# A decoder layer on one core: cross-attention in float32 on 32-row and 32-column tiles, feed forward with one rescale

## The chip, the cores and the metric

The kernel runs on one core of a Trainium2 chip. The metric is the device time of one execution in microseconds (us). Five engines work side by side, each through its own list of instructions: TensorE (PE; its weight loads are listed apart as PEld), VectorE (DVE), ScalarE (ACT), GpSimd (POOL) and SyncE (SP), which issues the transfers. They wait for one another on semaphores.

## The reference

There are 64 sequences of 128 tokens by 256 features, in float32. Three sublayers follow one another, each with a residual and a layer norm behind it:

```
x = layernorm(x + self_attention(x))          # 16 heads of 64
x = layernorm(x + cross_attention(x, ctx))    # 16 heads of 16
x = layernorm(x + feed_forward(x))            # 256 -> 704 -> 256

cross_attention:  q = x @ Wq.T;  k = ctx @ Wk.T;  v = ctx @ Wv.T       # per head of 16
                  q, k = rope(rms_norm(q) * w_q), rope(rms_norm(k) * w_k)
                  softmax(q k^T / 4) v, then @ Wo.T
feed_forward:     fp4_linear(silu(fp4_linear(x, gate)) * fp4_linear(x, up), down)
fp4_linear(x, w): both operands, in blocks of 16 along the last axis:
                  scale = max(|block|) / 6;  q = nearest of 0 .5 1 1.5 2 3 4 6 with sign;  q * scale
                  then x @ w.T
```

## The kernel before

The three sublayers are three functions, `self_attention` (lines 76 to 513, not touched), `cross_attention` (516 to 1062) and `feed_forward` (1130 to 1621). Each is a block of its own: the engines meet at its end before the next begins, and x passes from one to the next through DRAM. In each block every engine has a function with the whole order of its work written by hand; `every_group` runs its inner function `group` over 16 groups of four sequences (the first and last group unrolled, the rest a loop). "Batch n" is one sequence. Within `group` the work on neighbouring batches is interleaved: the scores of batch n, the rest of batch n - 1, the projections of batch n + 2 and so on. So the order in `group` and the semaphores decide everything; there is no scheduler.

**How products are made.** TensorE takes float32 operands in two ways. As float32r it makes one pass at reduced precision; a full product then needs a split of each operand into a high part (a rounded copy) and a low part (the rest) and three products, hi·hi, lo·hi and hi·lo: `split_matmuls` (lines 38 to 40). As plain float32 one product does, and the trace holds two TensorE records for it.

**Cross-attention before, per batch.** `transpose_in` (L665) transposes x and the context, ACT copies the high part, DVE subtracts for the low part. `project` makes q (256 columns) and k, v (512 columns) by split products. ACT brings q and k to SBUF (`keep_qk`, L785). DVE sums squares (L863 to L867) and makes a first guess of the root (L49), POOL refines it. DVE and POOL turn q and k by the rotation (L875, L1013, L881), `finish_q` (DVE, L890) and `finish_k` (POOL, L1027) scale them, TensorE transposes them (L684), and `split_qk` makes high and low parts, for k four times, each masked to one of four heads (ACT L798, DVE L897). `scores` (L694) is called twice per batch, for eight heads each: three split products of 512 columns on each half of 64 rows. DVE takes the negated maximum (L905), ACT the exponentials (L810), TensorE transposes the probabilities (L702) and ACT copies them out (L816). `weigh` (L711) is called twice: for each of eight heads the transposed probabilities are the stationary operand, 128 by 128, and v with a column of ones is the moving one, 17 columns; the 17th gives the sum. `normalise_o` (DVE: a reciprocal of 16 columns, L938, and a multiplication, L940), a transpose, a split, `project_out` by split products, and the layer norm follow.

**Feed forward before, per batch.** x is quantised four batches at a time (`qx`: a scale per block of 16, its reciprocal, a division on POOL, the rounding on ACT and DVE). `rescale` on POOL (L1125) multiplies the grid values by the scale twice, by a high and by a low part of it, which `split_scales` (DVE, L1090 and L1092) has made. TensorE transposes both parts (L1290), ACT copies them (`keep_xt`), and `gate_up` makes 18 split products. `hidden` on DVE multiplies by the silu, takes block maxima (L1072), the scale (L1079), the reciprocal (L1081, L1083) and splits the scale; POOL divides (L1097), ACT and DVE round (L1104, L1113, L1119), POOL rescales twice (L1125), TensorE transposes twelve times (L1310), ACT copies (`keep_ht`, L1369), and `down` makes 18 split products (lines 38 to 40, into `f_d_bank`). DVE adds the residual (L1478). Before the loop the weights are quantised and transposed in the same way.

Of the kernel before, what the change touches and what calls it, by code (L numbers as in the profile page):

```python
# [515 lines left out]
def cross_attention(nc, x_dram, ctx_dram, wqt_dram, wkt_dram, wvt_dram, wot_dram, q_norm_dram, k_norm_dram,  # L516
                    rope_dram, ident_dram, out_dram):


# [9 lines left out]
    VC = HD + 1  # L529
    NV = 4  # L530
    assert S == P and D == 2 * P and HEADS == 16

    with ExitStack() as ctx:
# [6 lines left out]
        def sem(name):  # L540
            return ctx.enter_context(nc.semaphore("c_" + name))

        stage = sb("stage", [P, 4, KC, D])
        wq_hi, wq_lo = sb("wq_hi", [P, KC, D], F32R), sb("wq_lo", [P, KC, D], F32R)
        wkv_hi, wkv_lo = sb("wkv_hi", [P, KC, 2 * D], F32R), sb("wkv_lo", [P, KC, 2 * D], F32R)
        wo_hi, wo_lo = sb("wo_hi", [P, KC, D], F32R), sb("wo_lo", [P, KC, D], F32R)
# [11 lines left out]
        head_mask = sb("head_mask", [P, NV])  # L558
        qt_hi, qt_lo = sb("qt_hi", [P, 2, D], F32R), sb("qt_lo", [P, 2, D], F32R)
        kt_hi, kt_lo = sb("kt_hi", [P, 2, KC, NV, P], F32R), sb("kt_lo", [P, 2, KC, NV, P], F32R)  # L560
        v = sb("v", [P, GB, HEADS, VC])
        probs = sb("probs", [P, 2, NV, P])
        pt = sb("pt", [P, KC, 2, NV, P])
        neg_max = sb("neg_max", [P, 2, NV])
        rsum = sb("rsum", [P, HEADS])
        o_norm = sb("o_norm", [P, D])
        ot_hi, ot_lo = sb("ot_hi", [P, KC, P], F32R), sb("ot_lo", [P, KC, P], F32R)
        y = sb("y", [P, GB, D])
        stats, mv = sb("stats", [P, 6]), sb("mv", [P, 2])
        var, rstd, var_h, var_t = (sb(name, [P, 1]) for name in ("var", "rstd", "var_h", "var_t"))  # L570

        s_bank = [bank("s_bank0"), bank("s_bank1")]
        t_bank = [bank("t_bank0"), bank("t_bank1")]
        m_bank = [bank(f"m_bank{i}") for i in range(4)]

        loaded, res_loaded, stored = ([sem(f"{name}{b}") for b in range(GB)] for name in ("loaded", "res_loaded", "stored"))
        w_loaded, const_loaded, rope_loaded = sem("w_loaded"), sem("const_loaded"), sem("rope_loaded")
        w_hi_ready, w_lo_ready = sem("w_hi_ready"), sem("w_lo_ready")
        consts_ready = sem("consts_ready")
        rope_ready = sem("rope_ready")  # L580

        xt_done, qkv_done, qk_done = sem("xt_done"), sem("qkv_done"), sem("qk_done")
        s_done = sem("s_done")
        t_done = [sem("t_done0"), sem("t_done1")]
        pv_done, ot_done, wo_done = sem("pv_done"), sem("ot_done"), sem("wo_done")

        xt_hi_ready, qk_kept, qk_hi_ready, ot_hi_ready = sem("xt_hi_ready"), sem("qk_kept"), sem("qk_hi_ready"), sem("ot_hi_ready")
        v_kept = sem("v_kept")
        probs_ready = [sem("probs_ready0"), sem("probs_ready1")]
        pt_ready = [sem("pt_ready0"), sem("pt_ready1")]  # L590

        xt_lo_ready, ms_ready, ot_lo_ready = sem("xt_lo_ready"), sem("ms_ready"), sem("ot_lo_ready")
        qk_lo_ready = sem("qk_lo_ready")
# [16 lines left out]
        def _(sp):  # L610
            def load(n, b):
                sp.dma_start(x_in[:, b, :], x_dram[n]).then_inc(loaded[b], 16)
                sp.dma_start(ctx_in[:, b, :], ctx_dram[n]).then_inc(loaded[b], 16)

            def load_residual(n, b):
                sp.dma_start(x_res[:, b, :], x_dram[n]).then_inc(res_loaded[b], 16)

            for b in range(GB):
                sp.sem_inc(stored[b], 16)
            sp.dma_start(ident[:, :], ident_dram).then_inc(const_loaded, 16)  # L620
            load(0, 0)
            for i, (src, _, _) in enumerate(weights):
                sp.dma_start(stage[:, i, :, :], src.rearrange("(c p) n -> p c n", p=P)).then_inc(w_loaded, 16)
# [150 lines left out]
        def _(act):  # L774
# [44 lines left out]
            def group(g, first, last_group):  # L819
                for b in range(GB):  # L820
# [11 lines left out]
                    if next2:  # L832
                        keep_v(b + 2)
# [830 lines left out]
```

## Time and profile before

| | us |
|---|---|
| time, median of 3 runs (range) | 2874.04 (2871.15 to 2876.78) |
| the profiled execution's own time | 2868.55 |
| span of its trace | 2866.8 |
| TensorE busy | 2610.8 (91%) |
| VectorE busy | 2026.5 (71%) |
| ScalarE busy | 1529.2 (53%) |
| GpSimd busy | 1398.3 (49%) |

The shares are means over three stages that have different limits. In time the stages lie at about 0 to 1180 us (self-attention), 1180 to 2174 us (cross-attention) and 2174 to 2867 us (feed forward, whose first 54 us prepare the weights). The profile lists the granted TensorE clock as a share of full speed; the levels are 1.2 and 2.4 GHz, so a stretch at 0.81 was partly on the lower level. Busy time counts an instruction from start to end; neighbours on TensorE overlap, so where many are alike the distance between two starts is read, not the mean of one.

### The profile page before, as it was taken

The page shows a single profiled execution, that of the slowest core. Times are in us where ns is not written, and L with a number is a line of the kernel's source. Part 1 is how long each engine was busy: PE and PEld are TensorE (multiplying, and loading weights), DVE is VectorE, ACT ScalarE, POOL GpSimd, SP SyncE. Part 2 cuts the span into 40 slices and gives each one's busy share as a digit, 9 for nine tenths or more (in the row PEclk, how much of TensorE's full clock was granted, in tenths as well). Part 3 has the DMA queues.
Part 4 walks back from the last instruction along what each step waited for, and adds up shares of the span by engine and source line. Part 5 has one row for each costly group of instructions (what it writes and reads, how often), then busy time and mean ns, then how long its engine had stood idle before and what let it go on. Part 6 is the DMA issues. An engine that isn't in the chain of part 4 may idle for free. (4 is left out here: it accounts for less than half of the span.)

```text
span 2866.8 us, 57282 instructions
## 1 busy us (share of the span) xinstructions
PE 2610.8 (91%) x18884; PEld 2269.5 (79%) x18884; DVE 2026.5 (71%) x4119; ACT 1529.2 (53%) x4824; POOL 1398.3 (49%) x2936
## 2 busy tenths in 40 slices
PE   7999999999999999589999999999993888888887
PEld 6888888888888888578888888888882777777776
DVE  4555555555555555477877777888786899989996
ACT  4555555555555555266766666766672344444443
POOL 1222222333332222355665555666553677777776
PEclk9999999999999999787877877888785899999998
DMA  2000000000000000101111111111101011110110
GB/s 84 16 23 22 22 22 22 22 22 22 22 22 22 22 22 15 61 23 36 33 35 37 37 36 30 37 37 37 37 23 61 19 44 41 39 44 30 44 44 26
DMA packets 94436, 92.37 MB, mean 32 GB/s; under 512 B 7472, under 2 KB 93360, under 8 KB 94384
## 3 DMA queue, kind: packets, MB, share of 16 engines
q1 hardware_dynamic: 94384, 91.71, 10.2%
q8 instruction: 29, 0.48, 0.1%
q14 instruction: 23, 0.19, 0.0%
HBM read 66.52 MB, written 25.17 MB: 32 GB/s over the span
## 5 line engine op out<-in xcount | busy, mean ns | idle before, releaser
L501 POOL TENSOR_TENSOR a_probs<-a_probs,a_rsum 128x512 f32<-128x512 f32 x256 | 266.3, 1040 | 790.4 <-DVE a_rsum L398 790.4
L338 ACT ACTIVATE a_probs<-a_s_bank,a_neg_max 128x128 f32<-128x128 f32 x1024 | 359.4, 376 | 321.8 <-DVE a_neg_max L439 321.8
L439 DVE TENSOR_REDUCE a_neg_max<-a_s_bank 128x4 f32<-128x512 f32 x256 | 164.9, 686 | 269.7 <-PE a_s_bank L235 269.7
L810 ACT ACTIVATE c_probs<-c_s_bank,c_neg_max 128x128 f32<-128x128 f32 x1024 | 278.2, 386 | 129.0 <-DVE c_neg_max L905 129.0
L711 PEld LDWEIGHTS c_m_bank<-c_v,c_pt 128*128 128x128 f32 x2048 | 282.7, 220 | 35.3 <-issue 31.4
L711 PE MATMUL c_m_bank<-c_v,c_pt 128*128 128x17 f32 x2048 | 288.7, 285 | 0.0
L1013 POOL TENSOR_TENSOR c_qk_sin<-c_qk_raw,c_rope_w 128x256 f32<-128x256 f32 x128 | 122.4, 975 | 219.4 <-ACT c_qk_raw L785 219.4
L38 PE MATMUL a_ab_bank<-a_xt_hi,a_w_hi 128*128 128x512 f32 x512 | 216.2, 422 | 4.9 <-DVE a_w_lo L468 4.9
L338 ACT ACTIVATION_READ_ACCUMULATOR a_probs<-a_s_bank,a_neg_max 128x1 f32 x1024 | 220.7, 216 | 0.0
L40 PE MATMUL a_ab_bank<-a_xt_hi,a_w_lo 128*128 128x512 f32 x512 | 202.4, 395 | 0.0
L39 PE MATMUL a_ab_bank<-a_xt_lo,a_w_hi 128*128 128x512 f32 x512 | 199.7, 390 | 0.0
L333 ACT ACTIVATE a_v<-a_ab_bank 128x512 f32<-128x512 f32 x128 | 76.5, 598 | 222.2 <-PE a_ab_bank L40 222.2
L905 DVE TENSOR_REDUCE c_neg_max<-c_s_bank 128x4 f32<-128x512 f32 x256 | 164.4, 684 | 43.1 <-PE c_s_bank L694 43.1
L702 PE MATMUL c_t_bank<-c_ident,c_probs 128*128 128x128 f32 x1024 | 192.4, 348 | 1.5 <-ACT c_probs L810 1.2
L702 PEld LDWEIGHTS c_t_bank<-c_ident,c_probs 128*128 128x128 f32 x1024 | 170.0, 192 | 14.5 <-ACT c_probs L810 4.5
L816 ACT ACTIVATE c_pt<-c_t_bank 128x512 f32<-128x512 f32 x256 | 147.8, 613 | 41.2 <-PE c_t_bank L702 40.9
L1104 ACT ACTIVATE f_qh_m<-f_qh_w 128x704 f32<-128x704 f32 x64 | 50.8, 793 | 216.7 <-POOL f_qh_w L1097 216.7
L398 DVE RECIPROCAL a_rsum<-a_rsum 128x4 f32<-128x4 f32 x256 | 45.6, 178 | 166.0 <-ACT a_probs L338 166.0
L260 PE MATMUL a_y_bank<-a_wo_hi,a_ot_hi 128*128 128x256 f32 x512 | 156.2, 305 | 5.5 <-DVE a_y L407 4.1
L38 PE MATMUL a_ab_bank<-a_w_hi,a_xt_hi 128*128 128x256 f32 x512 | 155.5, 304 | 4.6 <-DVE a_w_lo L468 4.6
L272 PE MATMUL a_t_bank<-a_ident,a_probs 128*128 128x128 f32 x1024 | 154.1, 273 | 4.3 <-POOL a_probs L501 3.5
L38 PE MATMUL f_gu_bank<-f_wgu,f_xt 128*128 128x512 f32 (+1 forms) x384 | 156.5, 407 | 1.5 <-DVE f_h L1459 0.8
(224 smaller groups left out, 8172.0 us busy)
## 6 DMA issues: line engine op xcount, KB each, us to landing
a_x_in<-in_x SPq DMA_DIRECT2D x16, 512.0 KB, 4.4
a_x_res<-in_x SPq DMA_DIRECT2D x16, 512.0 KB, 3.6
x<-a_y SPq DMA_DIRECT2D x16, 512.0 KB, 2.9
c_x_in<-x SPq DMA_DIRECT2D x64, 128.0 KB, 2.1
c_ctx_in<-in_ctx SPq DMA_DIRECT2D x64, 128.0 KB, 2.1
c_x_res<-x SPq DMA_DIRECT2D x64, 128.0 KB, 2.1
x<-c_y SPq DMA_DIRECT2D x64, 128.0 KB, 1.7
f_x_next<-x SPq DMA_DIRECT2D x16, 512.0 KB, 4.1
```

The costliest lines, as they stand in the source:

```text
L38: nc.tensor.matmul(out, stat[0], mov[0], start=start, stop=False)
L39: nc.tensor.matmul(out, stat[0], mov[1], start=False, stop=False)
L40: return nc.tensor.matmul(out, stat[1], mov[0], start=False, stop=stop)
L260: last = nc.tensor.matmul(dst, o[:, cols], m[:, pair, :], start=pair == 0 and b % 2 == 0 and i == 0, stop=pair == PAIRS - 1 and i == 2, sk ...
L272: last = nc.tensor.transpose(t_bank[:, b * P:(b + 1) * P], probs[:, s, b, :], ident[:, :])
L338: last = nc.scalar.activation(probs[:, s, b, :], s_bank[s][:, b * P:(b + 1) * P], ACT.Exp, bias=neg_max[:, s, b:b + 1], accum_out=rsum[:, ...
L439: nc.vector.tensor_reduce(neg_max[:, s, :], s_bank[s][:, :].rearrange("p (b n) -> p b n", b=GB), AX.X, ALU.max, negate=True).then_inc(max_ ...
L501: nc.gpsimd.tensor_tensor(probs[:, s, :, :], probs[:, s, :, :], rsum[:, s, :].unsqueeze(2).to_broadcast([P, GB, P]), ALU.mult).then_inc(no ...
L702: last = nc.tensor.transpose(t_bank[s][:, w * P:(w + 1) * P], probs[:, s, w, :], ident[:, :])
L711: last = nc.tensor.matmul(m_bank[3][:, h * VC:(h + 1) * VC], pt[:, c, s, w, :], v[:, b, h, :], start=True, stop=True)
L810: last = nc.scalar.activation(probs[:, s, w, :], s_bank[s][:, w * P:(w + 1) * P], ACT.Exp, bias=neg_max[:, s, w:w + 1])
L905: nc.vector.tensor_reduce(neg_max[:, s, :], s_bank[s][:, :].rearrange("p (w k) -> p w k", w=NV), AX.X, ALU.max, negate=True).then_inc(max_ ...
```

## The change

Cross-attention:

- The context comes transposed from the host side's layout (`ctxt`). The weights are used as they are loaded. All projections are plain float32 products: 2 of q, 2 of k, 2 of v, 2 of the output, 256 columns each. All splits into high and low parts are gone.
- `scores` is called once per batch: eight float32 products on tiles of 32 rows, 256 columns each, into four banks; k is masked twice, not four times. `negate_max` takes four maxima behind one semaphore.
- `weigh` is called once per batch: 16 products with v as the stationary operand, 32 columns wide (padded), and the transposed probabilities as the moving one, 128 columns; then 8 products with a constant matrix of ones, 256 columns, which leave each head's sum in every one of its rows. The output comes out transposed. `normalise_o` takes the reciprocal of all 256 columns.
- The transposes of the probabilities go through one bank, in four steps, copied out in turn by DVE (steps 0, 2) and ACT (steps 1, 3). The addition of the rotated parts goes from DVE to POOL, the norm's multiplication from DVE to ACT, and the norm's root is made once for two batches.

Feed forward:

- `rescale` multiplies once, by the whole scale; `split_scales` is gone. x is split behind its transposes, by a new `split_xt` on DVE, and `gate_up` waits for that. `down` makes six float32 products of 256 columns; the transposes of h are six, those of x two. The split of the gate and up weights is made in the same way by `split_banks` on DVE.

Self-attention stays as it is. The core of the diff, cross-attention first:

```diff
+            def scores(n):
+                pe.wait_ge(qkt_ready, n + 1)
+                for c in range(KC):
+                    for t in range(TILES):
+                        rows = slice(t * ROWS, (t + 1) * ROWS)
+                        last = nc.tensor.matmul(s_bank[t][:, c * 2 * P:(c + 1) * 2 * P], qt[rows, c, :],
+                                                kt[rows, c, :, :].rearrange("p w k -> p (w k)"), start=True, stop=True)
+                last.then_inc(s_done, 1)
...
+            def weigh(n, b):
+                for i in range(2):
+                    pe.wait_ge(pt_ready[i], 2 * n + 2)
                 for c in range(KC):
+                    for w in range(2):
+                        for t in range(TILES):
+                            nc.tensor.matmul(o_bank[t * ROWS:(t + 1) * ROWS, c * P:(c + 1) * P], v[:, b, 8 * c + 2 * t + w, :],
+                                             pt[:, t, c, w, :], start=w == 0, stop=w == 1)
+                for w in range(2):
+                    for t in range(TILES):
+                        last = nc.tensor.matmul(o_bank[t * ROWS:(t + 1) * ROWS, D:2 * D].rearrange("p (c q) -> p c q", c=KC), ones[:, w, :],
+                                                pt[:, t, :, w, :], start=w == 0, stop=w == 1)
+                last.then_inc(pv_done, 1)
...
+            def keep_qkt(n):
+                act.wait_ge(turned_done, n + 1)
+                nc.scalar.activation(qt[:, :, :].rearrange("p c t -> p (c t)"), qk_bank[:, 0:D], ACT.Copy)
+                for w in range(2):
+                    last = nc.scalar.activation(kt[:, :, w, :], qk_bank[:, D:2 * D].rearrange("p (c t) -> p c t", c=KC),
+                                                ACT.Copy, scale=head_mask[:, w:w + 1])
+                last.then_inc(qkt_ready, 1)
...
+            def keep_pt(n, t):
+                dve.wait_ge(t_done, TILES * n + t + 1)
+                nc.vector.tensor_copy(pt[:, t, :, :, :].rearrange("p c w q -> p (c w q)"), t_bank[:, :]).then_inc(pt_ready[0], 1)
 
             def normalise_o(n):
                 dve.wait_ge(pv_done, n + 1)
...
+                nc.vector.reciprocal(rsum[:, :, :].rearrange("p c q -> p (c q)"), o_bank[:, D:2 * D]).then_inc(rsum_ready, 1)
+                dve.wait_ge(rsum_ready, n + 1)
+                nc.vector.tensor_tensor(ot[:, :, :].rearrange("p c q -> p (c q)"), o_bank[:, 0:D],
+                                        rsum[:, :, :].rearrange("p c q -> p (c q)"), ALU.mult).then_inc(ot_ready, 1)
```

and the feed forward:

```diff
-def rescale(nc, dst, q, s_hi, s_lo, blocks):
-
-    for i, s in enumerate((s_hi, s_lo)):
-        last = nc.gpsimd.tensor_tensor(dst[:, i, :].rearrange("p (n k) -> p n k", k=BLOCK), q.rearrange("p (n k) -> p n k", k=BLOCK),
-                                       s.unsqueeze(2).to_broadcast([P, blocks, BLOCK]), ALU.mult)
-    return last
+def rescale(nc, dst, q, s, blocks):
+
+    return nc.gpsimd.tensor_tensor(dst.rearrange("p (n k) -> p n k", k=BLOCK), q.rearrange("p (n k) -> p n k", k=BLOCK),
+                                   s.unsqueeze(2).to_broadcast([P, blocks, BLOCK]), ALU.mult)
...
             def down(n):
                 pe.wait_ge(ht_ready, n + 1)
                 for c in range(FC):
                     rows = TAIL if c == FC - 1 else P
-                    hi, lo = (c, FC - 1 + c) if c < FC - 1 else (2 * FC - 2, 2 * FC - 1)
-                    last = split_matmuls(nc, d_bank[:, 0:D], (ht[0:rows, hi, :], ht[0:rows, lo, :]),
-                                         (wd[0:rows, 0, c, :], wd[0:rows, 1, c, :]), c == 0, c == FC - 1)
+                    last = nc.tensor.matmul(d_bank[:, 0:D], ht[0:rows, c, :], wd[0:rows, c, :], start=c == 0, stop=c == FC - 1)
...
+            def split_xt(n):
+                dve.wait_ge(xt_hi_ready, n + 1)
+                nc.vector.tensor_tensor(xt[:, 1, :, :].rearrange("p c t -> p (c t)"), xt_bank[:, 0:D],
+                                        f32(xt[:, 0, :, :]).rearrange("p c t -> p (c t)"), ALU.subtract).then_inc(xt_lo_ready, 1)
```

TensorE's list within the loop over cross-attention, in the kernel before, from the end of the first call of `scores` in a batch (REGISTER_ALU and ISA are waits):

```order
L694 MATMUL c_s_bank<-c_kt_hi,c_qt_lo 128x512 x2
L711 MATMUL c_m_bank<-c_v,c_pt 128x17 x8
L670 REGISTER_ALU
L38 MATMUL c_m_bank<-c_wq_hi,c_xt_hi 128x256
L39 MATMUL c_m_bank<-c_wq_lo,c_xt_hi 128x256
L40 MATMUL c_m_bank<-c_wq_hi,c_xt_lo 128x256
```

and in the changed kernel, from the one call of `scores` in a batch:

```order
L688 MATMUL c_s_bank<-c_kt,c_qt 128x256 x8
L661 ISA
L662 REGISTER_ALU
L664 MATMUL c_qk_bank<-c_wq,c_xt 128x256 x2
L666 MATMUL c_qk_bank<-c_wkv,c_ctxt 128x256 x2
L703 ISA
L707 MATMUL c_o_bank<-c_pt,c_v 32x128 x16
L711 MATMUL c_o_bank<-c_pt,c_ones 32x256 x8
L696 ISA
L698 MATMUL c_t_bank<-c_ident,c_probs 128x128 x4
L671 MATMUL c_v_bank<-c_wkv,c_ctxt 128x256 x2
L695 ISA
```

The probabilities' transposes (`c_t_bank`) stand in fours now and begin only behind the whole of `weigh`; before, they stood in eights, between two calls of it. VectorE's list at the start of a batch of cross-attention in the changed kernel:

```order
L877 TENSOR_REDUCE c_neg_max<-c_s_bank 128x4 x4
L867 REGISTER_ALU
L871 TENSOR_TENSOR c_q_rot<-c_qk_cos,c_rms 128x256
L848 REGISTER_ALU
L850 TENSOR_TENSOR c_qk_sq<-c_qk_raw 128x512
L851 ISA
L852 TENSOR_REDUCE c_ms<-c_qk_sq 128x32
L853 REGISTER_ALU
L854 TENSOR_SCALAR c_ms<-c_ms 128x32
```

and the rows that follow there shortly after:

```order
L886 RECIPROCAL c_rsum<-c_o_bank 128x256
L888 TENSOR_TENSOR c_ot<-c_o_bank,c_rsum 128x256
L881 ISA
L882 COPY c_pt<-c_t_bank 128x512
L863 TENSOR_TENSOR c_qk_cos<-c_qk_raw,c_rope_w 128x512
```

The copy of the transposed probabilities (L882, new on this engine) stands behind the maxima, the sum of squares and the reciprocal. VectorE in a batch of the feed forward, before:

```order
L1081 RECIPROCAL f_qh_rs<-f_qh_s 128x44
L1082 REGISTER_ALU
L1083 TENSOR_SCALAR f_qh_rs<-f_qh_rs 128x44
L1090 TENSOR_SCALAR f_sh_hi<-f_qh_s 128x44
L1091 REGISTER_ALU
L1092 TENSOR_TENSOR f_sh_lo<-f_qh_s,f_sh_hi 128x44
L1475 REGISTER_ALU
```

and now:

```order
L1049 RECIPROCAL f_qh_rs<-f_sh 128x44
L1050 REGISTER_ALU
L1051 TENSOR_SCALAR f_qh_rs<-f_qh_rs 128x44
L1406 REGISTER_ALU
L1407 TENSOR_TENSOR f_xt<-f_xt_bank,f_xt 128x256
L1433 REGISTER_ALU
```

Where the split of h's scale stood, the split of the next batch's x stands, with a wait for ACT's copy of it.

## Rows read from the trace of the kernel before

**Rows 1.** Windows: cross-attention's loop, feed forward's weights, feed forward's loop; columns above.
```profile
core 0: us, PE busy (x) PEld busy (x) DVE busy (x) ACT busy (x) POOL busy (x), PEclk, DMA share, GB/s
1230.00:2110.00 880.00, 836.97 (x5268) 717.60 (x5267) 697.82 (x1665) 600.08 (x1799) 526.61 (x1714) 0.81 0.11 34
2174.00:2228.00 54.00, 16.43 (x91) 14.22 (x92) 39.99 (x54) 17.40 (x34) 19.37 (x14) 0.51 0.22 71
2228.00:2850.00 622.00, 527.58 (x3266) 459.43 (x3265) 569.12 (x928) 265.80 (x391) 460.14 (x555) 0.92 0.12 37
```
**Rows 2.** Windows of two single batches of cross-attention, same columns.
```profile
1401.67:1419.24 17.57, 16.67 (x89) 14.27 (x88) 11.98 (x30) 9.97 (x31) 8.84 (x29) 0.66 0.16 47
1419.24:1431.80 12.56, 12.54 (x90) 10.83 (x89) 11.02 (x24) 9.95 (x31) 8.87 (x29) 0.93 0.06 17
```
**Rows 3.** Timeline, self-attention, TensorE: start, length in us, tile, rows, type, records.
```profile
1040.97 0.60 PE L272 MATMUL a_t_bank<-a_ident,a_probs 128*128 128x128 f32 x4
...
1042.60 0.28 PE L260 MATMUL a_y_bank<-a_wo_lo,a_ot_hi 128*128 128x256 f32 x1
1042.72 0.28 PE L260 MATMUL a_y_bank<-a_wo_hi,a_ot_lo 128*128 128x256 f32 x1
1042.93 1.16 PE L235 MATMUL a_s_bank<-a_kt,a_qt 64*128 64x128 f32 x16
```
**Rows 4.** Groups by line, self-attention: busy us, mean ns, idle before, releaser.
```profile
L235 PE MATMUL a_s_bank<-a_kt,a_qt 64*128 64x128 f32 x2032 | 147.6, 285 | 0.0
...
L398 DVE RECIPROCAL a_rsum<-a_rsum 128x4 f32<-128x4 f32 x254 | 45.2, 178 | 163.8 <-ACT a_probs L338 163.8
```
**Rows 5.** Groups by line, cross-attention, same columns.
```profile
L810 ACT ACTIVATE c_probs<-c_s_bank,c_neg_max 128x128 f32<-128x128 f32 x1008 | 273.8, 386 | 123.0 <-DVE c_neg_max L905 123.0
...
L905 DVE TENSOR_REDUCE c_neg_max<-c_s_bank 128x4 f32<-128x512 f32 x252 | 161.8, 684 | 41.8 <-PE c_s_bank L694 41.8
L816 ACT ACTIVATE c_pt<-c_t_bank 128x512 f32<-128x512 f32 x253 | 146.0, 614 | 39.8 <-PE c_t_bank L702 39.6
...
L798 ACT ACTIVATE c_kt_hi<-c_m_bank,c_head_mask 128x256 fp32r<-128x256 f32 x252 | 98.4, 481 | 0.0
...
L863 DVE TENSOR_TENSOR c_qk_sq<-c_qk_raw 128x512 f32<-128x512 f32 x62 | 44.7, 721 | 49.5 <-ACT c_qk_raw L785 49.4
...
L867 DVE TENSOR_SCALAR c_ms<-c_ms 128x32 f32<-128x32 f32 x62 | 31.1, 502 | 2.2
...
L938 DVE RECIPROCAL c_rsum<-c_m_bank 128x16 f32<-128x16 f32 x63 | 16.2, 257 | 63.7 <-PE c_m_bank L711 63.7
```
**Rows 6.** Timeline, TensorE, within the batch at clock 0.66 of Rows 2.
```profile
1406.06 2.23 PE L711 MATMUL c_m_bank<-c_v,c_pt 128*128 128x17 f32 x16
...
1411.58 3.59 PE L711 MATMUL c_m_bank<-c_v,c_pt 128*128 128x17 f32 x16
```
**Rows 7.** Groups by line, feed forward's loop, same columns as Rows 4.
```profile
L1092 DVE TENSOR_TENSOR f_sh_lo<-f_qh_s,f_sh_hi 128x44 f32<-128x44 f32 x64 | 89.8, 1403 | 2.2
...
L1125 POOL TENSOR_TENSOR f_hq<-f_qh_q,f_sh_lo 128x704 fp32r<-128x704 f32 x63 | 87.4, 1387 | 0.0
...
L1079 DVE TENSOR_SCALAR f_qh_s<-f_qh_s 128x44 f32<-128x44 f32 x64 | 50.3, 786 | 2.2
...
L1290 PE MATMUL f_xt_bank<-f_ident_r,f_xq 128*128 128x128 f32 x252 | 31.7, 249 | 60.4 <-POOL f_xq L1125 60.4
...
L1478 DVE TENSOR_TENSOR f_y<-f_d_bank,f_x_res 128x256 f32<-128x256 f32 x62 | 25.6, 412 | 0.7 <-PE f_d_bank L40 0.5
...
L1081 DVE RECIPROCAL f_qx_rs<-f_qx_s 128x64 f32<-128x64 f32 x15 | 8.3, 553 | 0.5
...
L1079 DVE TENSOR_SCALAR f_qx_s<-f_qx_s 128x64 f32<-128x64 f32 x15 | 2.8, 188 | 0.0
```
**Rows 8.** Timeline, feed forward: one batch's division on POOL beside VectorE.
```profile
2501.78 1.39 POOL L1097 TENSOR_TENSOR f_qh_w<-f_h,f_qh_rs 128x704 f32<-128x704 f32 x1 [0.81 <-DVE f_qh_rs L1083]
2501.83 1.40 DVE L1092 TENSOR_TENSOR f_sh_lo<-f_qh_s,f_sh_hi 128x44 f32<-128x44 f32 x1
```

More of the change, by code:

```diff
@@ new lines, in keep_qkt, with exponent @@
+            def keep_qkt(n):
[5 more added lines that the diff above has]
+                last.then_inc(qkt_ready, 1)
+            def exponent(n, t):
+                act.wait_ge(max_ready, TILES * n + t + 1)
+                for i in range(4):
+                    last = nc.scalar.activation(probs[:, t, i, :], s_bank[t][:, i * P:(i + 1) * P], ACT.Exp, bias=neg_max[:, t, i:i + 1])
+                last.then_inc(probs_ready, 1)
@@ new lines, in variance @@
+            def variance(m):
+                if not (isinstance(m, int) and m == 0):
+                    dve.wait_ge(rstd_ready, m)
+                dve.wait_ge(stats_ready, 2 * m + 2)
+                dve.sem_inc(mv_ready, 1)
+                for i in range(2):
+                    last = nc.vector.bn_aggr(mv[:, i, :], stats[:, i, :])
+                last.then_inc(mv_ready, 1)
+                dve.wait_ge(mv_ready, 2 * m + 2)
+                nc.vector.tensor_scalar(var[:, :], mv[:, :, 1:2].rearrange("p i o -> p (i o)"), LN_EPS, None, ALU.add).then_inc(var_ready, 1)
@@ L990, in _ @@
-            turn(1)
-            split_in(2)
-            add_turned(1)
-            split_qk(0, 0)
+            nc.vector.memset(v[:, :, :, :], 0.0).then_inc(masks_ready, 1)
+            dve.wait_ge(const_loaded, 16)
+            nc.vector.tensor_reduce(head_mask[:, :], ident[:, :].rearrange("p (s w d) -> p w s d", s=TILES, w=2), AX.XY,
+                                    ALU.add).then_inc(masks_ready, 1)
+            for w in range(2):
+                nc.vector.memset(ones[:, w, (1 - w) * HD:(2 - w) * HD], 0.0)
@@ L994, in _ @@
+            for w in range(2):
+                last = nc.vector.memset(ones[:, w, w * HD:(w + 1) * HD], 1.0)
+            last.then_inc(masks_ready, 1)
+            dve.wait_ge(rope_ready, 3)
+            for n in range(2):
+                sum_squares(n)
+                turn(n)
+                if n == 0:
+                    finish_q(0)
             every_group(dve, G, group)
             normalise_o(B - 1)
-            apply_norm(B - 3, (B - 3) % GB)
-            variance(B - 2, (B - 2) % GB)
@@ L1305, in transpose_h @@
                 pe.wait_ge(hq_ready, n + 1)
-                order = [(i, c) for i in range(2) for c in range(FC - 1)] + [(0, FC - 1), (1, FC - 1)]
-                for at, (i, c) in enumerate(order):
+                for c in range(FC):
                     cols = slice(c * P, min((c + 1) * P, F))
                     rows = cols.stop - cols.start
-                    last = nc.tensor.transpose(h_bank[0:rows, at * P:(at + 1) * P].bitcast(F32R), hq[:, i, cols], ident_r[:, :])
+                    last = nc.tensor.transpose(h_bank[0:rows, c * P:(c + 1) * P], hq[:, cols], ident[:, :])
                 last.then_inc(ht_done, 1)
@@ L1423, in _ @@
         def _(dve):
-            X_LINKS = 6
+            X_LINKS = 5
             x_blocks = x_next[:, :, :].rearrange("p b (n k) -> p (b n) k", k=BLOCK)
@@ L1519, in _ @@
                     round_piece(i - 1)
+                if 2 <= i < GU_PIECES + 2:
+                    split_banks(i - 2)
             max_x(0)
@@ L1525, in _ @@
             round_x(0, True)
+            split_xt(0)
             def group(g, first, last_group):
@@ L1536, in group @@
                     hidden(n, b)
+                    if not last_group or b + 1 < GB:
+                        split_xt(n + 1)
                     if not (first and b < 2):
```

623 lines of the change are left out of this document (273 added, 350 removed).

## The prediction

> **What bounds the kernel now.** I read the page's slices first, then windows by stage, because the three stages have nothing in common but the order. In cross-attention's loop [rows 1] ACT issues 30 instructions per batch (16 exponentials, 14 copies), so 1799 of them are 60 batches and a batch takes 880 / 60 = 14.67 us. PE is busy 13.9 of these, at a granted clock of 0.81: its work is the bound, and its clock moves it. One batch took 12.56 us at 0.93, another 17.57 at 0.66 [rows 2], 18.6 us per unit of clock, which gives 11.3 at full clock. Within the slow one, a `weigh` call of 16 records of 17 columns took 2.23 us and a later one 3.59 [rows 6]: the clock falls to its lower level around stretches in which TensorE loads weights and streams little. In the feed forward's loop, with 64 batches by the count of L1092 [rows 7], a batch takes 622 / 64 = 9.72 us; DVE is busy 8.89 of these, PE 8.24 at clock 0.92, POOL 7.19 [rows 1]: DVE is the bound. Its largest oddity is L1092: 1.403 us for 44 columns. It starts 0.05 us after POOL's division and ends with it [rows 8], so it spends that time blocked. The 54 us before that loop prepare the weights, at clock 0.51 [rows 1].
>
> **Cross-attention, TensorE's work.** A float32 transpose of 128 columns starts every (0.60 - 0.27) / 3 = 0.11 us, and a float32r product of 256 columns every 0.12 [rows 3]: float32 streams at half the rate. A full float32 product is two records. So 256 columns cost 0.22 a record, 0.44 a product. On tiles of 64 rows, eight products of 128 columns (16 records) take 1.16 us [rows 3], 0.13 each after the first, where alone they would be 0.22: two tiles run beside each other. Whether four do, no row shows. I take two, that is half a product's price: scores 8 x 0.22 = 1.8, `weigh` 16 x 0.11 = 1.8, sums 8 x 0.22 = 1.8. The six projections are 2.6 for q, k and v and 0.85 for the output; 22 transposes are 2.4. Sum 11.2 us, about what PE needed at full clock before (11.3 with its gaps). So PE gains nothing in work; what counts is the clock and the chain.
>
> **The chain round one batch.** It starts with `scores` (2.1 us with the last product's way through). Four maxima of 0.68 [rows 5] end at 4.8, `finish_q` at 5.3. `sum_squares` (0.72 [rows 5], a reduction of about 0.7, L867 at 0.50 and two small ones) ends at 7.8. Meanwhile PE has projected q and k (1.7) and run `weigh` and the sums, done at 7.5, so DVE is the later. Then comes the reciprocal of 256 columns: 178 ns for 4 columns [rows 4], 257 for 16 [rows 5], 553 for 64 [rows 7], a straight line of 6.25 ns a column, gives 0.15 + 256 x 0.00625 = 1.75 us, to 9.55; the multiplication of about 0.43 ends at 10.0. Only then does DVE copy the first step's transposes, 0.65, to 10.65. This is a new wait: the single bank is free only now, and behind it on PE stand the next transposes of probabilities, those of q and k, the output's projection and `transpose_in`. Transposes 0.6, ACT's copy 0.6 [rows 5], the last four exponentials at 273.8 / 1008 = 0.27 each, 1.1, then three copies of `keep_qkt` at 0.39 [rows 5], 1.1: 14.1 us, and the next scores start. PE has about 2.3 us of gaps in it.
>
> At full clock this is 14.1, longer than before's 11.3; at before's clock of 0.81, TensorE is on the lower level for 0.38 of the time (1.2 of 2.4 GHz), which lengthens the 2.7 us of PE in the chain by 1.0, to 15.1. The 17-column stretches are gone and every product streams 128 or 256 columns at two passes, so I expect a clock near 0.9 and take 14.5. Against 14.67: -0.17 x 62 batches = -11 us (ends -35 and +27). No split of weights at the start and a shorter end, less two or three: -5. **Cross-attention: -16 us.**
>
> **Feed forward.** Off DVE per batch go L1092 (-1.40) and the mask before it (-0.19, priced as the small scaling [rows 7]). L1079 takes 0.786 on 44 columns but 0.188 on 64 [rows 7]; it is held up while POOL makes its second rescaling (1.39), which goes: -0.60, or nothing if POOL's first pass holds it up. `split_xt` adds 0.42 (the price of L1478, also PSUM with SBUF, 256 columns). DVE's busy time is then 8.89 - 1.40 - 0.19 - 0.60 + 0.42 = 7.12. Its idle time of 0.83 stays, and I add 0.4 for new waits: `split_xt` waits for POOL's x, PE's transposes and ACT's copy, as PE already waits 60.4 us for that x [rows 7], and behind it on DVE stand the residual, the next maxima and rounding, for which PE and POOL wait. That is 8.35 per batch, -1.37 x 64 = -86 us (with no gain in L1079 and waits of 0.8: -0.7, -45; with neither wait nor idle rise: -1.85, -118). PE's part, now 6 float32 products of 256 columns (2.6 us) for 18 split ones and 8 transposes for 16, comes to about 7.3 and hides under that; POOL loses 2.0 of 7.2. If L1092's wait only moved on to the next DVE instruction, the gain would be rival three's.
>
> The row shows L1092 held for POOL's whole instruction, while L1478 with one operand in PSUM kept to 0.412 [rows 7, 8]. The Trainium skill, SBUF — State Buffer, section "SBUF: two separate sides", says why: VectorE and GpSimd share a port pair that is locked for a whole instruction, and VectorE wants it with two SBUF operands or in a two-port mode. By it `split_xt`, which reads PSUM, is not held, and the full 1.40 comes back; the trace agrees as far as L1478 goes.
>
> At the start, POOL's second rescaling of each piece of weights (1.39 x 1024 / 704 = 2.0 us) goes, half of the transposes too, and `split_banks` adds 6 subtractions of about 0.7 on DVE; of these I leave -5 (0 to -10) [rows 1, 7].
>
> **Sum.** -16 - 86 - 5 = -107 on the profiled execution's 2868.55, so 2762; the runs' median lies 5.5 above that execution: 2767. From the ends of the terms, its own range is 2715 to 2830.
>
> **Rivals.** *One: slower, because the tiles do not overlap.* If products on 32-row and 32-column tiles run one after another, scores, `weigh` and sums are 3.5 each: PE needs 10.5 + 3.4 + 2.4 = 16.3, and with waits 16.7 a batch; +2.03 x 62 = +126, less 96 elsewhere, +30: 2904. It decides from a period of 14.67 + 96 / 62 = 16.2 on. Against it are the eight products in 1.16 us [rows 3, 4]; for it, that no row has tiles of 32. The same end is reached if the clock stays low through the 1.75 us reciprocal.
>
> *Two: all four tiles run at once.* Then scores take 0.9 of the 1.8 and the chain is 13.2: -1.47 x 62 = -91, with the rest -187: 2687. For it: the 64-row pairs did overlap fully. Against: weight loads of four tiles must keep up, and in `weigh` the 16 records of 17 columns started 0.14 apart at best [rows 6].
> The Trainium skill, TensorEngine Tiling (Array Packing), section "Key Properties", states that tiles load and multiply independently, which is this rival; it also states that a change of tiling mode drains the engine, which would cost both ways. The trace shows 64-row scores starting 0.21 behind a full-array product, where such products follow at 0.12 [rows 3]: 0.1 per change, and four changes per batch before and after.
>
> *Three: only part of the feed forward's gain comes,* since `split_xt` puts PE, ACT and POOL into DVE's own order: 9.05 a batch, -43; in all -64: 2810.
>
> **Chances.** Forecast 0.52, rival one 0.14, two 0.20, three 0.12; 0.02 for no change. I hold cross-attention for the open part and feed forward for the sure one: the latter takes blocked time off the engine that bounds it. The range reaches from rival two to nearly rival one, 2680 to 2885. A difference of under 0.2% could not be told from no change here. Faster by more: forecast, two and three nearly whole, 0.83; within: 0.03; slower: 0.14.
>
> **What would show it.** In the profile after: the reciprocal on 128x256 near 1.75 us; DVE's copy of the probabilities starting after it; eight scores in about 2 us (0.9 for rival two, 3.5 for one); a cross-attention batch of 14 to 15 us at a clock above 0.85; the scaling of f_sh (L1047) near 0.2; a feed forward batch of 8.0 to 8.9 with DVE still busiest. The prediction is wrong if scores take over 3 us, if the clock in cross-attention falls below 0.75, or if PE waits for `split_xt` in each batch.

## The result and the profile after

The changed kernel takes 2788.38 us (median of 4 runs, 2784.65 to 2791.05), against 2873.0 for the kernel before beside it: a ratio of 0.9703, 95% interval 0.9686 to 0.972. The forecast was 2767 within 2680 to 2885. The profiled spans are 2866.8 and 2788.3 us. By stage, from the first to the last instruction on each stage's tiles:

| stage | before | after | forecast |
|---|---|---|---|
| self-attention | 1190.7 | 1192.1 | 0 |
| cross-attention | 976.8 | 976.9 | -16 |
| feed forward | 690.3 | 610.0 | -91 |
| of it: start, to the first h | 54.5 | 48.9 | -5 |
| of it: loop, first to last h | 613.0 | 540.5 | -86 |

All of the gain lies in the feed forward; cross-attention took exactly as long as before, though it now waits elsewhere. First windows of the changed kernel, to be read beside [rows 1, 2]: cross-attention's loop, feed forward's loop, then two single batches of cross-attention.

```profile
1230.00:2110.00 880.00, 687.67 (x6058) 520.70 (x6059) 620.31 (x1097) 489.11 (x1485) 477.33 (x1249) 0.84 0.12 34
...
2224.60:2765.00 540.40, 491.23 (x2364) 388.04 (x2364) 459.43 (x836) 210.95 (x386) 328.98 (x426) 0.99 0.14 42
...
1800.04:1815.77 15.73, 12.55 (x110) 9.56 (x113) 10.80 (x21) 7.81 (x24) 9.01 (x25) 0.78 0.16 48
1815.77:1830.11 14.34, 10.94 (x106) 8.09 (x102) 10.13 (x18) 8.68 (x26) 7.02 (x17) 0.88 0.07 20
```

In cross-attention TensorE's busy time fell from 837 to 688 of 880 us, and its clock rose only from 0.81 to 0.84: TensorE has stopped being the bound and nothing became faster. The mean period between two batches' sums of squares, without the first two batches, is 14.72 us, 14.67 before. In the feed forward the period between two batches' h is 8.58 for 9.73, and the busiest engine has changed: TensorE 491.23 of 540.40 us, VectorE 459.43.

One batch of cross-attention in the changed kernel, timeline of TensorE and VectorE, with one line of ScalarE:

```profile
1796.93 1.15 PE L688 MATMUL c_s_bank<-c_kt,c_qt 32*128 32x256 f32 x16
1798.15 2.48 DVE L877 TENSOR_REDUCE c_neg_max<-c_s_bank 128x4 f32<-128x512 f32 x4 [0.87 <-PE c_s_bank L688]
...
1800.83 1.05 PE L711 MATMUL c_o_bank<-c_pt,c_ones 128*32 128x256 f32 x16
1801.81 0.66 PE L698 MATMUL c_t_bank<-c_ident,c_probs 128*128 128x128 f32 x4
1802.30 1.03 PE L671 MATMUL c_v_bank<-c_wkv,c_ctxt 128*128 128x256 f32 x4
...
1803.57 1.75 DVE L886 RECIPROCAL c_rsum<-c_o_bank 128x256 f32<-128x256 f32 x1
1805.36 0.42 DVE L888 TENSOR_TENSOR c_ot<-c_o_bank,c_rsum 128x256 f32<-128x256 f32 x1
1805.70 0.68 DVE L882 COPY c_pt<-c_t_bank 128x512 f32<-128x512 f32 x1
1806.51 1.11 PE L698 MATMUL c_t_bank<-c_ident,c_probs 128*128 128x128 f32 x4 [3.18 <-DVE c_pt L882]
...
1808.38 1.11 PE L698 MATMUL c_t_bank<-c_ident,c_probs 128*128 128x128 f32 x4
1809.28 1.91 PE L718 MATMUL c_v_bank<-c_wo,c_ot 128*128 128x256 f32 x4
...
1809.41 0.88 ACT L791 ACTIVATE c_kt<-c_qk_bank,c_head_mask 128x256 f32<-128x256 f32 x2
...
1811.42 1.06 PE L698 MATMUL c_t_bank<-c_ident,c_probs 128*128 128x128 f32 x4
1812.41 1.27 PE L688 MATMUL c_s_bank<-c_kt,c_qt 32*128 32x256 f32 x16
```

Read it from the scores down. The reciprocal takes 1.75 us, and the copy (L882) stands behind it. TensorE waits 3.18 us for that copy. Then its list runs without a real gap to the next scores, but slowly: four transposes take 1.11 us where the first four took 0.66, and `project_out` takes 1.91 where `project_v`, the same four records, took 1.03. The clock is at its lower level there: it fell at the gap. In the whole loop the trace has 60 gaps of TensorE over 2 us and 60 falls of the clock; all falls but the first lie within 0.9 us of the end of a gap. ScalarE's `keep_qkt` (L791) ends 2.1 us before the scores start, so they do not wait for it.

Four groups by line of the feed forward's loop, to set beside [rows 7]:

```profile
L1083 POOL TENSOR_TENSOR f_hq<-f_qh_q,f_sh 128x704 f32<-128x704 f32 x62 | 99.9, 1611 | 105.6 <-DVE f_qh_q L1078 105.6
L1047 DVE TENSOR_SCALAR f_sh<-f_sh 128x44 f32<-128x44 f32 x63 | 28.1, 447 | 2.2
L1407 DVE TENSOR_TENSOR f_xt<-f_xt_bank,f_xt 128x256 fp32r<-128x256 f32 x63 | 26.7, 424 | 0.0
L1436 DVE TENSOR_TENSOR f_y<-f_d_bank,f_x_res 128x256 f32<-128x256 f32 x61 | 25.7, 422 | 29.9 <-PE f_d_bank L1273 29.7 <-issue 0.2
```

The split of x costs 0.424 us in the mean, 0.426 at most, so it is not held; the scaling is 0.447 for 0.786, not 0.19; and VectorE, which stood idle 0.7 us before the residual (the last line) in the whole loop before, stands idle 29.9 there now, nearly all of it for `down`.

### The profile page after: what moved, and what is told of

Its sections match the earlier page's. It is cut to its first block and busy times, and to the rows that moved or that the text cites. A ratio compares the mean times of both kernels' runs of the same rounds, so it can differ in the third digit from the quotient of the medians.

```text
span 2788.3 us, 55076 instructions
## 1 busy us (share of the span) xinstructions
PE 2420.6 (87%) x18850; PEld 1987.3 (71%) x18850; DVE 1838.0 (66%) x3427; ACT 1357.7 (49%) x4487; POOL 1208.7 (43%) x2292
## 3 DMA queue, kind: packets, MB, share of 16 engines
q1 hardware_dynamic: 102064, 91.71, 10.6%
## 5 line engine op out<-in xcount | busy, mean ns | idle before, releaser
L698 PE MATMUL c_t_bank<-c_ident,c_probs 128*128 128x128 f32 x1024 | 222.5, 356 | 207.3 <-DVE c_pt L882 202.0
L698 PEld LDWEIGHTS c_t_bank<-c_ident,c_probs 128*128 128x128 f32 x1024 | 150.6, 180 | 279.4 <-issue 228.9
L798 ACT ACTIVATE c_probs<-c_s_bank,c_neg_max 128x128 f32<-128x128 f32 x1024 | 284.8, 382 | 64.9 <-DVE c_neg_max L877 64.9
L980 POOL TENSOR_TENSOR c_k_rot<-c_qk_cos,c_rms 128x256 f32<-128x256 f32 x64 | 57.5, 899 | 330.4 <-DVE c_q_rot L871 330.4
L1273 PE MATMUL f_d_bank<-f_wd,f_ht 128*128 128x256 f32 (+1 forms) x768 | 193.9, 395 | 3.5 <-ACT f_ht L1324 3.5
L803 ACT ACTIVATE c_pt<-c_t_bank 128x512 f32<-128x512 f32 x128 | 76.0, 594 | 245.9 <-PE c_t_bank L698 244.7
L882 DVE COPY c_pt<-c_t_bank 128x512 f32<-128x512 f32 x128 | 87.8, 686 | 135.8 <-PE c_t_bank L698 135.8
L1273 PEld LDWEIGHTS f_d_bank<-f_wd,f_ht 128*128 128x128 f32 (+1 forms) x768 | 138.5, 193 | 40.2 <-issue 25.8
```

Of the source, the lines that this page charges most:

```text
L698: last = nc.tensor.transpose(t_bank[:, i * P:(i + 1) * P], probs[:, t, i, :], ident[:, :])
L798: last = nc.scalar.activation(probs[:, t, i, :], s_bank[t][:, i * P:(i + 1) * P], ACT.Exp, bias=neg_max[:, t, i:i + 1])
L1273: last = nc.tensor.matmul(d_bank[:, 0:D], ht[0:rows, c, :], wd[0:rows, c, :], start=c == 0, stop=c == FC - 1)
```

## The experiments

Each ratio is against the kernel before, run beside it on the same chip. "Period" is the mean per batch, in cross-attention and in the feed forward; the clock is that of cross-attention's loop, from 1300 us to 1900 or 2000 us. The untouched old cross-attention varies between runs (14.44 to 14.78 us here), so the gains of the feed forward are read from its own period.

| run | us | ratio (95%) | cross period, clock | feed forward period |
|---|---|---|---|---|
| before | 2873.0 | 1 | 14.67, 0.81 | 9.73 |
| changed | 2788.4 | 0.9703 (0.9686 to 0.972) | 14.72, 0.85 | 8.58 |
| cross_only | 2871.3 | 1.0021 (0.9999 to 1.0043) | 14.69, 0.85 | 9.67 |
| ffn_only | 2779.8 | 0.9692 (0.9653 to 0.9732) | 14.69, 0.81 | 8.64 |
| filler | 2685.3 | 0.9367 (0.933 to 0.9404) | 13.04, 1.00 | 8.58 |
| recip16 | 2620.1 | 0.9114 (0.9063 to 0.9165) | 12.15, 0.95 | 8.59 |
| early_copy | 2590.7 | 0.9036 (0.9001 to 0.9072) | 11.62, 1.00 | 8.62 |
| early_both | 2571.0 | 0.8943 (0.8893 to 0.8993) | 11.29, 1.00 | 8.63 |
| act_copy | 2573.3 | 0.893 (0.8894 to 0.8967) | 11.31, 1.00 | 8.59 |
| tile_order | 2788.6 | 0.9698 (0.9644 to 0.9752) | 14.71, 0.85 | 8.59 |
| no_h_split | 2834.4 | 0.986 (0.9802 to 0.9919) | 14.56, 0.82 | 9.33 |
| no_h_pass | 2872.7 | 1.0001 (0.9968 to 1.0034) | 14.44, 0.82 | 9.78 |
| no_split_no_pass | 2836.1 | 0.9876 (0.9825 to 0.9928) | 14.78, 0.81 | 9.18 |
| two_rescales | 2810.9 | 0.976 (0.9723 to 0.9797) | 14.69, 0.85 | 8.95 |

**One part alone.** The two functions, with their helpers, exchanged between the kernels, nothing else edited.

> The new cross-attention with the old feed forward. Theory: the traces show cross-attention's stage at 976.8 us before and 976.9 after, so the new one is worth nothing: 2871 to 2877, as before. Rival: the two parts depend on each other (loads, the clock at the stage's border), and cross-attention alone gives the 16 us that were forecast, about 2857.

> The old cross-attention with the new feed forward. Theory: the whole gain is here, 690 to 610 us in the stage: 2873 - 82 = 2791, the same as the changed kernel. Rival: as for the run with the new cross-attention alone, the remainder, 2805.

The new cross-attention alone gives nothing (1.0021, with 1 inside the interval), the new feed forward alone the whole (0.9692 against 0.9703). The parts do not depend on each other, and the forecast 16 us are not there.

**The copy ahead of the reciprocal.** One call moved on VectorE:

```diff
-                    if not head:
-                        normalise_o(n - 1)
                     keep_pt(n, 0)
+                    if not head:
+                        normalise_o(n - 1)
```

> The changed kernel with one step moved: on VectorE the copy of the first transposed probabilities (keep_pt of step 0) stands before the reciprocal and multiplication of normalise_o, not behind them. Theory: TensorE's gap behind the first four transposes is what the chain of a batch waits for; the copy starts 2.17 us earlier, and the clock falls less in the shorter gap: 1.5 to 2.5 us less for each of 62 batches, 2633 to 2695. Rival: another engine (ScalarE's exponentials and copies) is just behind, and the wait moves to project_out, which needs normalise_o: at most 0.5 us a batch, 2757 to 2788.

It gave 3.1 us a batch, more than the 2.17 by which the copy moved. The timeline shows why: the gap fell from 3.18 to 1.06 us, the transposes are 0.65 each time, `project_out` 1.10.

```profile
1809.71 0.65 PE L698 MATMUL c_t_bank<-c_ident,c_probs 128*128 128x128 f32 x4
1811.47 0.68 DVE L882 COPY c_pt<-c_t_bank 128x512 f32<-128x512 f32 x1
1812.07 1.75 DVE L886 RECIPROCAL c_rsum<-c_o_bank 128x256 f32<-128x256 f32 x1
1812.29 0.65 PE L698 MATMUL c_t_bank<-c_ident,c_probs 128*128 128x128 f32 x4 [1.06 <-DVE c_pt L882]
...
1814.42 1.10 PE L718 MATMUL c_v_bank<-c_wo,c_ot 128*128 128x256 f32 x4
```

The theory holds, and the result lies below its own range, 2633: the part of the clock was larger than I had put it. Against the next run, whose clock is at 1.00 too, the move is worth 13.04 - 11.62 = 1.42 us a batch; the other 1.68 are the clock's.

**Work put into the gap.** Six useless products before `project_v`:

```diff
                     if next2:
+                        for _ in range(6):
+                            nc.tensor.matmul(v_bank[:, D:2 * D], ctxt[:, (b + 2) % GB, 0, :], wkv[:, 0, D:2 * D], start=True, stop=True)
                         project_v((b + 2) % GB)
```

> The changed kernel with six float32 products of 256 columns more per batch of cross-attention, before project_v, in the gap in which TensorE waits for VectorE's copy; their result is overwritten. No wait is taken away. Theory with the clock: they hold the granted clock up through the gap (0.84 to above 0.95), so the transposes and project_out behind it run at the higher level: project_out 1.0 for 1.9 us, 0.7 to 1.4 us less a batch, 2701 to 2745. Rival: the wait alone sets the period, the clock only fills its slack: 2780 to 2800, or slower by the added work.

TensorE does 2.6 us more per batch, no wait is taken away, and the kernel is 103 us faster than the changed one: 13.04 us a batch for 14.72.

```profile
1300.00:1900.00 600.00, 557.89 (x5224) 432.41 (x5224) 480.40 (x849) 373.17 (x1149) 367.87 (x960) 1.00 0.14 40
```
```profile
1800.86 2.76 PE L736 MATMUL c_v_bank<-c_wkv,c_ctxt 128*128 128x256 f32 x12
1803.45 1.03 PE L671 MATMUL c_v_bank<-c_wkv,c_ctxt 128*128 128x256 f32 x4
1805.07 0.65 PE L698 MATMUL c_t_bank<-c_ident,c_probs 128*128 128x128 f32 x4 [0.58 <-DVE c_pt L884]
...
1806.97 1.03 PE L718 MATMUL c_v_bank<-c_wo,c_ot 128*128 128x256 f32 x4
...
1808.58 1.15 PE L688 MATMUL c_s_bank<-c_kt,c_qt 32*128 32x256 f32 x16
```

The window first: granted clock 1.00. In the timeline `project_out` (L718) is back at 1.03. The result lies below the theory's range, 2701, for the same reason as the run above. So 13.04 us is the chain at full clock, and the other 1.68 us of the changed kernel's batch are the clock's: TensorE idles 3.18 us, the clock falls, and what falls into the lower level is the row of steps between the copy and the next scores.

**The reciprocal.** Taken over 16 columns only:

```diff
-                nc.vector.reciprocal(rsum[:, :, :].rearrange("p c q -> p (c q)"), o_bank[:, D:2 * D]).then_inc(rsum_ready, 1)
+                nc.vector.reciprocal(rsum[:, 0, 0:16], o_bank[:, D:D + 16]).then_inc(rsum_ready, 1)
```

> The changed kernel with the reciprocal of normalise_o taken over 16 columns in place of 256 (the other factors stay at one, so the normalisation is left out for them). Theory: in the changed kernel the reciprocal lies on the chain of a batch, before VectorE's copy: 1750 - 257 ns = 1.5 us a batch, 62 times, and more where the shorter gap holds the clock up: 2650 to 2696. Rival: TensorE's own list behind the copy, or ScalarE's, sets the period: less than 0.3 us a batch, 2770 to 2788.

2.57 us a batch for 1.49 us of reciprocal; the rest comes with the clock, 0.95 for 0.85. It is on the chain, and the result lies below the range that was given for the same reason as before.

**The order of the tiles.**

```diff
-                for c in range(KC):
-                    for t in range(TILES):
+                for t in range(TILES):
+                    for c in range(KC):
```

> The changed kernel with the eight products of scores in another order: both of one 32-row tile, then both of the next. Nothing else moves. Theory: the changed kernel's 16 records took 1.13 us because four tiles run at once; in this order only neighbours overlap, five steps of 0.44 where two were, 2.2 us; scores lie on the chain, +1.0 to +1.4 us a batch, 2850 to 2875. Rival: tiles do not decide it (the loads do): 1.13 us again and 2780 to 2795.

The rival held: 2788.6. The 16 records of the scores, in this order:

```profile
1500.74 1.23 PE L688 MATMUL c_s_bank<-c_kt,c_qt 32*128 32x256 f32 x16
```

They take 1.23 us here; over all 64 batches the median is 1.17, and 1.15 in the changed kernel. The single records show why: in either order the first four start within 20 to 40 ns, the next four mostly 0.3 us later (0.28 to 0.57), each further four 0.22 later in a batch at full clock, which is the price of one record. So the list need not alternate, and all four tiles run at once, which is the premise of the prediction's rival two: eight products of 0.44 us would be 3.5 one by one and 1.8 in pairs.

**The feed forward, taken apart.** First L1092 for h left out, then GpSimd's second multiplication of h, then both; and that multiplication put back into the changed kernel (the second diff holds from the second batch on; its condition is left out here):

```diff
-                split_scales(nc, dve, qh_link, at + 4, qh, sh[0][:, b % 2, :], sh[1][:, b % 2, :], HB)
+                nc.vector.tensor_scalar(sh[0][:, b % 2, :].bitcast(I32), qh["s"][:, 0:HB].bitcast(I32), -(1 << 14), None,
+                                        ALU.bitwise_and).then_inc(qh_link, 1)
```
```diff
-                rescale(nc, hq[:, :, :], qh["q"][:, :], sh[0][:, b % 2, :], sh[1][:, b % 2, :], HB).then_inc(hq_ready, 1)
+                nc.gpsimd.tensor_tensor(hq[:, 0, :].rearrange("p (n k) -> p n k", k=BLOCK), qh["q"][:, :].rearrange("p (n k) -> p n k", k=BLOCK),
+                                        sh[0][:, b % 2, :].unsqueeze(2).to_broadcast([P, HB, BLOCK]), ALU.mult).then_inc(hq_ready, 1)
```
```diff
+                rescale(nc, hq_low[:, :], qh["q"][:, :], sh[:, b % 2, :], HB)
                 rescale(nc, hq[:, :], qh["q"][:, :], sh[:, b % 2, :], HB).then_inc(hq_ready, 1)
```

> The kernel before with one instruction of its feed forward left out: L1092 for h, the low part of the scale (it stays zero, so the low part of h is left out; GpSimd still multiplies by it). Theory: the instruction waits 1.4 us for GpSimd's division on the engine that bounds the loop, and that time comes back: -1.0 to -1.4 us for 64 batches, 2776 to 2802 against 2866. Rival: GpSimd's second multiplication, which is still there, or another held instruction takes its place: under 0.5 us a batch, 2835 to 2866.

> The kernel before with GpSimd's second multiplication of h left out from the second batch on (the low part of h keeps what the first batch left; the split on VectorE stays). Theory: both share the loop; GpSimd's 1.4 us alone is worth about what it cost when it was put back into the changed kernel, 0.37 us a batch, and ends the hold on L1079: 20 to 40 us less, 2835 to 2855. Rival: VectorE is the only bound, it still waits in L1092: 2860 to 2872.

> The kernel before without both: L1092 for h and GpSimd's second multiplication of h. Transposes, products and x's path stay as before. Theory: together they make most of the feed forward's 74 us in the loop, 0.8 to 1.0 us a batch, 2808 to 2824. Rival: the rest of the change (TensorE's fewer transposes and products, x's second multiplication) carries half of it: 2825 to 2845.

> The changed kernel with GpSimd's multiplication of h by its scale done twice, the first time into a buffer that nobody reads: 1.4 us of GpSimd per batch of the feed forward as before the change, with nothing added on VectorE. Theory: the gain of the feed forward needs both, the split off VectorE and the second multiplication off GpSimd, since the first alone gave 23 of 80 us: +0.5 to +1.0 us for 64 batches, 2820 to 2852. Rival: VectorE alone bounds the loop and GpSimd has slack: 2785 to 2800.

L1092 took 1.403 us and its removal gave 0.40 a batch: the rival, nearly to the number. Groups by line, each over 2228 to 2740 us: the kernel before, that run, the one without the second multiplication, the one without both, and the changed kernel:

```profile
L1290 PE MATMUL f_xt_bank<-f_ident_r,f_xq 128*128 128x128 f32 x212 | 26.7, 250 | 50.6 <-POOL f_xq L1125 50.6
...
L1083 DVE TENSOR_SCALAR f_qh_rs<-f_qh_rs 128x44 f32<-128x44 f32 x53 | 17.8, 336 | 1.8
```
```profile
L1079 DVE TENSOR_SCALAR f_qh_s<-f_qh_s 128x44 f32<-128x44 f32 x55 | 30.0, 545 | 1.9
L1083 DVE TENSOR_SCALAR f_qh_rs<-f_qh_rs 128x44 f32<-128x44 f32 x55 | 28.0, 508 | 1.9
...
L1481 DVE TENSOR_TENSOR f_y<-f_d_bank,f_x_res 128x256 f32<-128x256 f32 x54 | 22.9, 425 | 23.0 <-PE f_d_bank L40 21.5
```
```profile
L1290 PE MATMUL f_xt_bank<-f_ident_r,f_xq 128*128 128x128 f32 x208 | 28.4, 266 | 66.2 <-POOL f_xq L1125 66.2
...
L1079 DVE TENSOR_SCALAR f_qh_s<-f_qh_s 128x44 f32<-128x44 f32 x52 | 24.1, 464 | 1.8
...
L1478 DVE TENSOR_TENSOR f_y<-f_d_bank,f_x_res 128x256 f32<-128x256 f32 x52 | 21.5, 413 | 14.8 <-PE f_d_bank L40 14.8
```
```profile
L1290 PE MATMUL f_xt_bank<-f_ident_r,f_xq 128*128 128x128 f32 x224 | 27.9, 247 | 57.2 <-POOL f_xq L1125 57.2
...
L1481 DVE TENSOR_TENSOR f_y<-f_d_bank,f_x_res 128x256 f32<-128x256 f32 x53 | 22.5, 424 | 41.6 <-PE f_d_bank L40 41.6
L1079 DVE TENSOR_SCALAR f_qh_s<-f_qh_s 128x44 f32<-128x44 f32 x56 | 22.0, 393 | 1.9
L1083 DVE TENSOR_SCALAR f_qh_rs<-f_qh_rs 128x44 f32<-128x44 f32 x56 | 19.1, 340 | 1.9
```
```profile
L1247 PE MATMUL f_xt_bank<-f_ident,f_xq 128*128 128x128 f32 x118 | 24.1, 286 | 39.3 <-POOL f_xq L1083 39.3
```

The blocked time turned into other waits: 21.5 us in 54 batches for TensorE's `down` (0.5 before), without both 41.6 in 53, and a short scaling, L1083, grew from 0.336 to 0.508. Leaving out the second multiplication alone gave nothing (9.78), the rival's time. But its reason, that VectorE is the only bound, does not hold: L1079 fell from 0.790 to 0.464 us, VectorE was busy 447.64 us of the 520 from 2240 us on, for 478.39 before, and the loop was no faster; the time went into VectorE's wait for `down` (14.8 us) and TensorE's for x (66.2 us for 50.6). What set the period there stays open. Both together gave 0.55 of the 1.15 us; the rival held there too. Put back into the changed kernel, the multiplication costs 0.37, below the range of the theory and above that of the rival. So the terms do not add. The other 0.6 us, about half, lies in the rest of the change: x's second multiplication, eight transposes fewer in 16, the float32 `down`, the mask that those runs kept (0.18 us), and the clock, 0.99 for 0.95. The trace points at x's path, since TensorE's wait for GpSimd's x falls from 57.2 us in 56 batches to 39.3 in 59, 0.36 us a batch; but no run here separates these.

**A faster version.** `early_both` moves the second copy, too, ahead of the rotation's multiplication and the variance; `act_copy` gives it to ScalarE.

```diff
+                    keep_pt(n, 2)
                     if next2:
                         turn(n + 2)
                     if b % 2 == 1 and not (first and b == 1):
                         variance(2 * g - 1 + b // 2)
-                    keep_pt(n, 2)
```

> The run with the early copy, and VectorE's second copy (step 2) moved before the rotation's multiplication and the variance too. Theory: what is left of the chain waits for that copy, which starts 0.9 us after its transposes: 0.2 to 0.6 us less a batch, 2553 to 2578. Rival: VectorE is busy 87% of that loop and is the bound itself: 2585 to 2592.

> The run with both copies early, and the copy of step 2 on ScalarE in place of VectorE, ahead of keep_qkt. Theory: VectorE, busy 10.1 of 11.3 us, sets the period by now and loses 0.68: 10.7 to 11.0 a batch, 2537 to 2555. Rival: the copy now stands ahead of ScalarE's three copies of keep_qkt, for which the scores wait: 2570 to 2600.

The first gave 20 us more, in its range: 2571.0 us, 10.6% below the kernel before, and no run was clearly faster. The second gave nothing more. Its time is the rival's; the rival's reason explains little of it. ScalarE's copies of `keep_qkt` (L789, L791) do end just before the scores begin, but TensorE's weight loads for the scores wait only 0.20 us for them, where 0.17 us pass in `early_both` with nothing waited for. From the first copy's transposes to the scores TensorE takes 3.85 us here (below, first and last line) and 3.83 in `early_both`; the rest of the period, from the scores to those transposes, is 7.46 in both. By this the copy that was moved lay on neither part any more.

```profile
1704.86 0.65 PE L698 MATMUL c_t_bank<-c_ident,c_probs 128*128 128x128 f32 x4 [1.06 <-DVE c_pt L883]
...
1707.03 0.62 ACT L803 ACTIVATE c_pt<-c_t_bank 128x512 f32<-128x512 f32 x1
1707.51 0.42 ACT L789 ACTIVATE c_qt<-c_qk_bank 128x256 f32<-128x256 f32 x1
1707.77 0.89 ACT L791 ACTIVATE c_kt<-c_qk_bank,c_head_mask 128x256 f32<-128x256 f32 x2
1708.15 0.60 PE L698 MATMUL c_t_bank<-c_ident,c_probs 128*128 128x128 f32 x4
1708.71 1.15 PE L688 MATMUL c_s_bank<-c_kt,c_qt 32*128 32x256 f32 x16
```

## Why the prediction was right, and where its steps were not

The direction, the range and the place of most of the gain were right; the gain was 84.6 us where 107 were forecast, about midway between the forecast and rival three's 64. In part that was luck: two errors in cross-attention nearly cancelled, and the feed forward's sum came near with wrong parts. By its steps:

- *TensorE's work and the tiles.* Half a product's price per tile was wrong: four tiles run at once. Scores took 1.15 us, not 2.1. The Trainium skill, TensorEngine Tiling (Array Packing), section "Key Properties", states that tiles work independently, and the trace agrees, in either order of the list.
- *The chain round a batch.* Its first half was right step for step: the reciprocal at 1.75 us by the straight line, the copy behind it, the wait on the single bank. Its end was wrong. I closed the ring through ScalarE's exponentials and `keep_qkt`, but `keep_qkt` ended 2.1 us before the scores. TensorE's own list closes the ring, with the transposes, `project_out` and `transpose_in` between copy and scores. At full clock the ring is 13.04 us (filler), not 14.1: the tiles took about 1.0 off.
- *The clock.* This is the term that was mis-sized. I put the loss at 0.4 us a batch, since only 2.7 us of TensorE lay in my chain and I expected a clock near 0.9. It was 0.84 to 0.85 and the loss 1.68, because I had not seen that the lower level comes just behind the gap and covers the steps that close the ring. Two errors, 1.1 us too much in the chain and 1.3 too little for the clock, nearly cancelled; 14.72 came out near 14.5 by that luck alone.
- *Feed forward.* 8.58 us against 8.35, start 5.6 us against 5. The sum was nearly right, its parts were not: L1092's 1.40 us and the 0.60 of L1079 were put down as time that comes back, and the runs showed 0.40 for the first alone and 0.55 for both together with the second multiplication. That the whole 1.40 comes back did not follow from the hold, since TensorE's `down` was late next. The Trainium skill, SBUF — State Buffer, section "SBUF: two separate sides", has the port pair of VectorE and GpSimd locked for a whole instruction, and VectorE wanting it with two SBUF inputs or in a two-port mode; the trace agrees, with L1092 at 1.403 us beside GpSimd's 1.39 and `split_xt`, which has one input in PSUM, at 0.424. The hold on L1079 was only in part the second multiplication's: without that it still took 0.464 us. I had added 0.4 for new waits at `split_xt`; TensorE waited for it in 17 of 63 batches, 8.7 us in all, and the larger new wait is VectorE's for `down`, 29.7 us in 61 batches. TensorE's part was put at 7.3 us, hidden under VectorE; it was 491.23 / 63 = 7.8, above VectorE's 7.3, so the sum had put at nothing a saving on TensorE and in x's path that the runs leave open as the other 0.6 us.
- *The rivals.* One did not occur: TensorE needs 687.67 / 60 = 11.5 us a batch, at both levels, not 16.3. Two had the right premise and the wrong time, since the clock took back what the tiles gave. Three's feed forward did not occur, 8.58 a batch for its 9.05, though in the total it was nearly as close (2810) as the forecast (2767).
- *The arithmetic.* 1.37 x 64 is 88, not 86. With no gain in L1079 and waits of 0.8 a batch is 7.72 + 0.83 + 0.8 = 9.35, a gain of 0.37 and not 0.7; without new waits it is 1.77, not 1.85. The ends of the terms as written add up to 2706 and 2851, not 2715 and 2830. The measured 2788 lies within either.

## What to carry to other kernels

Before pricing a chain, follow every engine's own list between two of its waits: the ring closes through whichever list is longest, not through the data alone. Ask of each new gap on TensorE which steps come right behind it, for they may run at the lower clock; a copy moved ahead of a long instruction by 2.2 us gained 3.1 here, 1.4 by the wait and 1.7 by the clock. And an instruction's duration is not what its removal gives: 0.40 of 1.40 us where TensorE was late next, 2.57 for 1.49 where the clock came back with it. Look first at who is late next, and at what the clock does.

## What the runs showed of the hardware that I had not expected

- Useless work made the kernel faster: 2.6 us more of TensorE per batch, put into a gap of 3.2 us, held the granted clock at 1.00 and took 103 us off.
- Tiles of 32 rows start together whatever the order of the list: 16 records in 1.15 us alternating, 1.17 grouped (medians of 64 batches).
- A reciprocal of 256 columns took 1750 ns, the value of the line through 4, 16 and 64 columns.
